# Attention with post-norm and mixture of experts: the projections of queries, keys and values placed in other heads, and the loops written out

## What was changed

The odd products are laid out anew. For pair n (g is the head): q is projected in an odd head g, in turns 0 and 2, for pair g // 2 + 3; k in the even head behind it, in turns 0 and 2, for the same pair; v in turn 5 of an even head (first half) and of the odd head behind it (second half), for the next pair. GpSimd and the swapping DMA treat q and k one after the other, each with semaphores of its own. The loops of all engines, those of the feed-forward part too, are Python loops, so each pass is written out with constants; the slots of `pE` are numbered through all heads, where they were numbered anew after every four. Lines that begin with # name the engine and are no part of the code.

```diff
-ODD = ({0: ("q", 0), 2: ("q", 1), 4: ("k", 0), 6: ("k", 1), 8: ("m", 0)},
-       {2: ("v", 0), 5: ("v", 1), 8: ("m", 0)})
-def odd_products(t, last):
-    if last and t == 3:
-        return {}
-    return {s: x for s, x in ODD[t % 2].items() if not (last and x[0] in ("q", "k"))}
-def is_static(x):
-    return isinstance(x, int)
-def entry(t, s, last):
-    before = sum(len(odd_products(u, last)) for u in range(t))
-    return 16 * t + s + before + sum(1 for u in odd_products(t, last) if u < s)
+def odd_products(g):
+    n = g // 2
+    found = {}
+    if g % 2 == 0:
+        if g == 0:
+            found.update({0: ("q", 0, 2), 2: ("q", 1, 2), 4: ("k", 0, 2), 6: ("k", 1, 2), 10: ("v", 0, 1)})
+        else:
+            if n + 2 < NB * PAIRS:
+                found.update({0: ("k", 0, n + 2), 2: ("k", 1, n + 2)})
+            if n + 1 < NB * PAIRS:
+                found[5] = ("v", 0, n + 1)
+    else:
+        if n + 3 < NB * PAIRS:
+            found.update({0: ("q", 0, n + 3), 2: ("q", 1, n + 3)})
+        if n + 1 < NB * PAIRS:
+            found[5] = ("v", 1, n + 1)
+    if g + 1 < NB * NH:
+        found[8] = ("m", 0, 0)
+    return found
+def count_entries():
+    at = PRO_ENTRIES
+    first = []
+    for g in range(NB * NH):
+        row = []
+        for s in range(16):
+            row.append(at)
+            at += 1 + (s in odd_products(g))
+        first.append(row)
+    return first, at
+ENTRY, ENTRIES = count_entries()
+def entry(g, s):
+    return ENTRY[g][s]
+def odd_entry(kind, half, n):
+    for g in range(NB * NH):
+        for s, x in odd_products(g).items():
+            if x == (kind, half, n):
+                return ENTRY[g][s] + 1
 def slot_free(i):
-    if i >= SLOTS:
-        return i - SLOTS + 1
-    return (-1, 0, -2)[i]
+    return i - SLOTS + 1
...
-            def swap():
+            def swap(k):
                 for r in range(2):
-                    sp.dma_start(qk_swap[64 * r:64 * r + 64, :, :],
-                                 qk_raw[64 - 64 * r:128 - 64 * r, :, :]).then_inc(swap_in, 16)
+                    sp.dma_start(qk_swap[64 * r:64 * r + 64, k, :],
+                                 qk_raw[64 - 64 * r:128 - 64 * r, k, :]).then_inc(swap_in[k], 16)
...
-            def body(j, last=False):
-                base = j * BODY_ENTRIES + PRO_ENTRIES
-                for t in range(4):
-                    n = j * 2 + t // 2
-                    if t % 2 == 0 and not (last and t == 2):
-                        sp.wait_ge(rope_done, n * 2 + 2)
-                        for h in range(2):
-                            if h and not (is_static(j) and j == 0 and t == 0):
-                                sp.wait_ge(e_full, base + entry(t, 0, last))
-                            spread((t // 2 + 1) % 2, h)
-                    if t % 2 == 0 and not last:
-                        sp.wait_ge(e_done, base + entry(t, 7, last))
-                        swap()
-                    for turn, (kind, _) in sorted(odd_products(t, last).items()):
-                        if kind == "m":
-                            sp.wait_ge(e_done, base + entry(t, turn, last) + 2)
-                            maxima(((t + 1) % 4) // 2, (t + 1) % 2)
-                    if is_static(j) and j == 0:
-                        load_later(t)
-            body(0)
-            with sp.Fori(1, BODIES - 1) as j:
-                body(j)
-            body(BODIES - 1, True)
-            sp.wait_ge(e_done, (BODIES - 1) * BODY_ENTRIES + PRO_ENTRIES + entry(2, 0, True))
+            for g in range(NB * NH):
+                n = g // 2
+                if g % 2 == 0 and n + 1 < NB * PAIRS:
+                    for k in range(2):
+                        sp.wait_ge(rope_done[k], n + 1)
+                    for h in range(2):
+                        if h and g:
+                            sp.wait_ge(e_full, entry(g, 0))
+                        spread((n + 1) % 2, h)
+                for turn, (kind, half, to) in sorted(odd_products(g).items()):
+                    if kind in "qk" and half:
+                        sp.wait_ge(rope_done["qk".index(kind)], to - 1)
+                        sp.wait_ge(e_done, entry(g, turn) + 2)
+                        swap("qk".index(kind))
+                    if kind == "m":
+                        sp.wait_ge(e_done, entry(g, turn) + 2)
+                        maxima((g + 1) // 2 % 2, (g + 1) % 2)
+                if g < 4:
+                    load_later(g)
...
             # TensorE
+            for g in range(NB * NH):
+                par, h = g // 2 % 2, g % 2
+                extra = odd_products(g)
+                for s in range(16):
+                    qh, kt = s // 8, s % 8
+                    at = entry(g, s)
+                    if s == 0:
+                        pe.wait_ge(mrow_in, g * 16 + 16)
+                    pe.wait_ge(e_done, slot_free(at))
+                    pe.matmul(pE[:, at % SLOTS, :], k_aug[:, par, h, kt * P:kt * P + P],
+                              q_aug[:, par, h, qh * HALF:qh * HALF + HALF],
+                              start=True, stop=True).then_inc(e_full, 1)
...
+                    def odd_product():
+                        if s in extra:
+                            kind, half, n = extra[s]
+                            slot = (at + 1) % SLOTS
+                            if kind == "m":
+                                pe.wait_ge(max_done, g * KT + 2 * KT)
+                            pe.wait_ge(e_done, slot_free(at + 1))
+                            if kind == "m":
+                                max_tr(slot, (g + 1) % 2)
+                            elif kind == "v":
+                                v_mm(slot, half, n // PAIRS, n % PAIRS)
+                            else:
+                                qk_mm(slot, kind, half, n // PAIRS, n % PAIRS)
...
             # ScalarE
+            for g in range(NB * NH):
+                extra = odd_products(g)
+                for s in range(16):
+                    at = entry(g, s)
+                    if g * 16 + s >= PBUF:
+                        act.wait_ge(pv_done, g * 16 + s - PBUF + 1)
+                    act.wait_ge(e_full, at + 1)
+                    act.activation(prob[:, s % PBUF, :], pE[:, at % SLOTS, :], ACT.Exp,
+                                   scale=SCALE).then_inc(e_done, 1)
+                    if s in extra:
+                        kind, half, n = extra[s]
+                        if kind in "qk" and half == 0:
+                            k = "qk".index(kind)
+                            act.wait_ge(cos_done[k], n - 1)
+                            act.wait_ge(swap_in[k], n * 32)
+                            act.wait_ge(bcol_done[k], n - 1)
+                        if kind == "v" and half == 0 and n > 1:
+                            act.wait_ge(pv_done, (g - 1) * 16 + 16)
+                        if kind == "m":
+                            act.wait_ge(mrow_in, g * 16 + 16)
+                        act.wait_ge(e_full, at + 2)
+                        evac((at + 1) % SLOTS, kind, half, n % 2)
...
             # GpSimd
-            def rotate(n, first):
-                for k in range(2):
-                    if not first:
-                        pool.wait_ge(e_done, (n - 2) * (BODY_ENTRIES // 2) + PRO_ENTRIES + entry(0, 3 + 4 * k, False))
-                    pool.tensor_tensor(qk_cos[:, k, :], qk_raw[:, k, :], cos[:], ALU.mult).then_inc(cos_done, 1)
-                pool.tensor_copy(bcol[:], bqk[:, :, bass.ds((n + 1) % PAIRS, 1)]
-                                 .rearrange("p k o -> p (k o)")).then_inc(bcol_done, 1)
-                pool.wait_ge(swap_in, n * 32 + 32)
-                for k in range(2):
-                    pool.tensor_tensor(qk_swap[:, k, :], qk_swap[:, k, :], sin[:], ALU.mult).then_inc(sin_done, 1)
-                if first:
-                    for h in range(2):
-                        pool.wait_ge(aug_in[h], 32)
-                else:
-                    for h in range(2):
-                        pool.wait_ge(aug_in[h], n * 48 - 16)
-                for k in range(2):
-                    pool.wait_ge(cos_done, (n - 1) * 2 + 1 + k)
-                    pool.wait_ge(sin_done, (n - 1) * 2 + 1 + k)
-                    pool.tensor_tensor(qk_rope[:, k, :], qk_cos[:, k, :], qk_swap[:, k, :],
-                                       ALU.add).then_inc(rope_done, 1)
+            def rotate_cos(n, k):
+                if n > 1:
+                    pool.wait_ge(rope_done[k], n - 1)
+                    pool.wait_ge(e_done, odd_entry("qk"[k], 1, n) + 1)
+                pool.tensor_tensor(qk_cos[:, k, :], qk_raw[:, k, :], cos[:], ALU.mult).then_inc(cos_done[k], 1)
+                pool.tensor_copy(bcol[:, k:k + 1], bqk[:, k, (n + 1) % PAIRS:(n + 1) % PAIRS + 1]).then_inc(bcol_done[k], 1)
+            def rotate_sin(n, k):
+                pool.wait_ge(swap_in[k], n * 32 + 32)
```

(186 more changed lines are left out.)

20 lines of the change are left out of this document (8 added, 12 removed).

## The computation

```python
# x: 4 x 1024 x 128 (bf16); 16 heads of 64
q, k, v = x @ Wq.T + bq, x @ Wk.T + bk, x @ Wv.T + bv     # split into heads
q, k = q * cos + rotate_half(q) * sin, k * cos + rotate_half(k) * sin
attn = softmax(q @ k.T / 8)                               # 1024 x 1024 for each of 64 heads
x = layernorm(x + (attn @ v) @ Wo.T + bo)
shared = silu(x @ w1.T) * (x @ w2.T) @ w3.T               # hidden 512
gates = sigmoid(x @ router.T) * (mask of the top 2 of 8, chosen with a bias)
routed = sum over experts e of (silu(x @ a_e.T) * (x @ b_e.T) * gates_e) @ c_e.T   # hidden 128
out = layernorm(x + shared + routed)
```

## Baseline

| | before |
|---|---|
| time, median of 3 (us) | 965.85 (965.68 to 966.56) |
| profiled execution: its time / its span (us) | 965.88 / 964.0 |
| TensorE matmul busy | 904.6 us (94%) |
| VectorE busy | 859.0 us (89%) |
| ScalarE busy | 735.7 us (76%) |
| GpSimd busy | 489.6 us (51%) |
| instruction queues q8 and q14 | 18 and 21 packets, 0.29 and 0.16 MB |

### Profiler output for the unedited kernel

The page is one execution under the profiler, slowest core; times in us unless marked ns, Lnnn a source line. Parts: engine busy times, 40 slices in busy tenths (PEclk is TensorE's granted clock), DMA queues, the critical chain, the costliest instruction groups (busy, mean ns, idle before and its releaser), DMA issues.

```text
span 964.0 us, 27784 instructions
## 1 busy us (share of the span) xinstructions
PE 904.6 (94%) x8425; PEld 578.4 (60%) x8425; DVE 859.0 (89%) x1423; ACT 735.7 (76%) x1415; POOL 489.6 (51%) x321
## 2 busy tenths in 40 slices
PE   3999999999999999999999999999989799999895
PEld 0355555555555555555555555555567668998785
DVE  5999999999999999999999999999836599999797
ACT  2599999999999999999999999999976533333230
POOL 2677666767776676777667767766242100000001
PEclk9999999999999999999999999999999899999998
DMA  5332221221112122111221211122000000000000
GB/s 152 102 106 62 57 55 44 55 55 44 44 46 63 45 48 61 44 44 44 57 53 44 66 44 44 44 54 56 8 29 1 1 1 12 13 11 12 12 12 23
DMA packets 21561, 42.47 MB, mean 44 GB/s; under 512 B 7443, under 2 KB 11539, under 8 KB 21395
## 3 DMA queue, kind: packets, MB, share of 16 engines
q1 hardware_dynamic: 21522, 42.01, 17.9%
HBM read 6.08 MB, written 2.10 MB: 8 GB/s over the span
## 4 chain that ended last, share of the span: by engine, by line
PE 59%; DVE 22%; issue 10%; ACT 7%; DMA 1%; POOL 1%; DVEq 1%; SPq 0%; ACTq 0%; POOLq 0%
DVE nmax L678 17%; PE ring L353 14%; PE pE L433 14%; PE pO L381 8%; ACT prob L946 6%; PE pE L606 4%; PE ring L606 4%; PE pE L619 3%; PE ring L619 3%; PE pO L619 3%; PE pE L361 2%; PE ring L508 2%; PE pE L367 1%; PE pE L515 1%; DVE arena L791 1%
## 5 line engine op out<-in xcount | busy, mean ns | idle before, releaser
L678 DVE TENSOR_REDUCE nmax<-ring 128x1 bf16<-128x1024 f32 x512 | 596.8, 1213 | 14.6 <-PE ring L353 14.6
L946 ACT ACTIVATE prob<-pE 128x512 bf16<-128x512 f32 x1024 | 550.3, 613 | 36.4 <-PE pE L433 29.1
L433 PE MATMUL pE<-qk_aug 128*128 128x512 bf16 x1024 | 372.0, 382 | 6.0
L353 PE MATMUL ring<-qk_aug 128*128 128x512 bf16 x1024 | 310.0, 385 | 18.6 <-DMA qk_aug<-qk_rope 8.6
L381 PEld LDWEIGHTS pO<-vt,prob 128*128 128x128 bf16 x4096 | 215.8, 98 | 115.9 <-ACT prob L946 0.6
L381 PE MATMUL pO<-vt,prob 128*128 128x65 bf16 x4096 | 249.7, 193 | 0.4 <-ACT prob L946 0.4
L1022 POOL TENSOR_TENSOR arena<-o_sum,recip 128x512 f32 (+1 forms) x64 | 66.9, 1045 | 187.6 <-DVE recip L690 187.6
L1036 POOL TENSOR_TENSOR qk_swap<-qk_swap,sin 128x1024 bf16<-128x1024 bf16 x62 | 130.3, 2124 | 34.7 <-DMA qk_swap<-qk_raw 34.7
L353 PEld LDWEIGHTS ring<-qk_aug 128*128 128x128 bf16 x1024 | 91.2, 97 | 93.9 <-DVE nmax L678 45.6
L1030 POOL TENSOR_TENSOR qk_cos<-qk_raw,cos 128x1024 bf16<-128x1024 bf16 x62 | 130.3, 2122 | 17.1 <-DVE qk_rope L673 13.9
L1046 POOL TENSOR_TENSOR qk_rope<-qk_cos,qk_swap 128x1024 bf16<-128x1024 bf16 x62 | 130.4, 2126 | 0.0
(11 more groups left out here) (107 smaller groups left out, 871.5 us busy)
## 6 DMA issues: line engine op xcount, KB each, us to landing
qk_swap<-qk_raw SPq DMA_DIRECT2D x64, 256.0 KB, 3.6
qk_aug<-qk_rope SPq DMA_DIRECT2D x128, 128.0 KB, 2.3
out_dram<-arena SPq DMA_DIRECT2D x8, 256.0 KB, 2.3
raw_w<-in_w_upT SPq DMA_DIRECT2D x4, 384.0 KB, 3.8
qk_aug<-nmax_t SPq DMA_DIRECT2D x64, 2.0 KB
xtok<-in_xtok SPq DMA_DIRECT2D x1, 1024.0 KB
qk_aug<-qk_aug SPq DMA_DIRECT2D x62, 2.0 KB, 1.9
xT<-in_xT SPq DMA_DIRECT2D x1, 768.0 KB, 6.3
```

The lines of the kernel that those rows point to most:

```text
L353: mm = pe.matmul(ring[:, r, half * 512:half * 512 + 512], q_aug[:, par, h, q * P:q * P + P], k_aug[:, par, h, half * 512:half * 512 + 512] ...
L433: pe.matmul(pE[:, at % SLOTS, :], k_aug[:, par, h, kt * P:kt * P + P], q_aug[:, par, h, qh * HALF:qh * HALF + HALF], start=True, stop=True ...
L678: dve.tensor_reduce(nmax[:, hp, q:q + 1], ring[:, r, :], AX.X, ALU.max, negate=True).then_inc(max_done, 1)
L946: act.activation(prob[:, s % PBUF, :], pE[:, at % SLOTS, :], ACT.Exp, scale=SCALE).then_inc(e_done, 1)
```

## Expected

With three engines nearly full in attention, VectorE's standstills were taken as the bound; 18 us from smoother projections plus 1 us from written-out loops, off 965.85 us, gave 947 us, range 934 to 961 us.

## Measured

Run time went down by 2.4%.

| | before | after |
|---|---|---|
| time, median (us) | 966.2 (965.68 to 968.42, 4 runs) | 943.39 (942.69 to 944.93, 4 runs) |
| ratio of after to before | | 0.9762, 95% interval 0.9742 to 0.9782 |
| span of the profiled execution (us) | 964.0 | 943.1 |
| instructions of all kinds | 27784 | 22737 |
| instruction queues q8 and q14, packets | 18 and 21 | 67 and 43 |

What follows compares the result with a forecast made beforehand.

Steps and rivals of the forecast that it cites:

- What bounds attention: Attention, about 40 to 700 us: VectorE's standstills where ScalarE is overfull count; a smoother order brings at most 35 us.
- 18 us from the new places: Attention: spreading the projections evenly over both heads saves 0.6 us a pair over 30 pairs, 18 us.
- the listed waits, 1.16 us a pair: VectorE, 200 to 600 us: 15.9 us before output copies plus 6.2 before row maxima, over 19 pairs.
- the remainder at 0.55 us: Attention: VectorE waiting expected to remain after the change, about 0.55 us a pair instead of 1.16.
- the first two rounds with an evacuation swallowed: Each attention head: its two remaining rounds with an evacuation cost no waiting, as now; the v half behind them costs some.
- 1 us for the written-out loops: Attention: constant addresses for TensorE's projection weight loads, mostly hidden, and score slots no longer restarting bring 1 us.
- The single stall: Feed-forward stage, bound by matmuls: one issue wait of 2.7 us may go or stay; nothing counted.
- The other side: Each second pair and feed-forward group: instruction fetch stalls of 2.7 us, 62 us, about 1009 us; chance of slower 0.13.
- 980 us for one wait every four pairs: Milder case of straight code stalling for instructions: one 2.7 us wait every four pairs leaves about 980 us.

## Afterwards

### Why the time of the prediction was right and its sum was not

The main cause of the 22.8 us is the writing out of the loops behind attention. With these alone written out the kernel took 952.9 us where the kernel before took 965.6: 12.7 us. The new places of the projections, with what hangs on them, bring 8 us: with all loops written out and the projections in their old places the kernel took 951.4 us, the changed one 943.4. Measured as ratios to the kernel before, which took 965.6 us beside the one and 966.2 beside the other, it is 9 us. The loops of attention bring 1 to 2 us: 952.1 us with all loops written out against 952.9 with only those behind attention is within the intervals, and their traces differ by 1.5 us between the first and the last head.

Some words for what follows. VectorE computes one reciprocal for each head, so the starts of the reciprocals time the heads. A round is two turns; in a round with an evacuation ScalarE also copies half a projection out of `pE`. Listed waits are the idle times long enough for the profile to name.

- **What bounds attention.** The prediction said that VectorE's idle time bounds what a smoother order can bring, and that this idle time stands where ScalarE is overfull. The place was right: idle times of 0.33 and 0.45 us stand behind the third and fourth round with an evacuation and vanish when two of the four move to the other head.
- **18 us from the new places.** This is the step that failed, by its size. It took the listed waits, 1.16 us a pair, as if all that left the list would come back as time, and put the remainder at 0.55 us. The list did fall to 0.42 us a pair, further than forecast, and from 1.02 us in the kernel with old places and all loops written out. But between that kernel and the changed one, a typical pair fell by 0.12 us only (21.08 to 20.96), and by 0.17 us on average, 4.4 us over 26 pairs. The rest of the listed time did not come back; it looks as if it had turned into waits too short for the list: three row maxima in a row took 3.64 us where they had taken 3.44, and VectorE's busy time a pair rose from 20.0 us before to 20.4 after for the same instructions. Nor are the first two rounds with an evacuation swallowed: heads at the end, without projections of q and k, take 9.79 us, and every head with two of them and a half of v 10.48. Outside these 26 pairs the last seven heads take 0.8 us less, and the first reciprocal comes 1.2 us earlier (49.79 to 48.63); that may be chance, as kernels with the same code up to there differ by 1.4 us. The traces of these two differ by 6.2 us in all, the timed runs by 8: the traced run of the changed kernel was its slowest (944.93 us, 1.5 above the median).
- **Smoothness as such.** With all projections of a pair in its even head a typical pair took 21.18 us, with the old places 21.08, evenly spread 20.96; the kernels took 953.4, 951.4 and 943.4 us. A projection costs most of its time wherever it stands; only about 0.1 us a pair depends on each of these steps in evenness.
- **1 us for the written-out loops.** This is the other step that failed. The prediction looked for the effect of loops in attention, where it is indeed 1 to 2 us, and said of the feed-forward part that it is bound by matmuls and that its stall may go or stay. It counted nothing for the output projection between the two. There a group of four tiles took 6.7 us with loops and 5.2 without. In the loop TensorE runs a register operation of 46 ns before each short transpose, and eight transposes took 0.78 us where they take 0.61 with constants. Right behind the branch back of TensorE's loop (208 ns) they started 0.57 us later and took 1.13 us, so about 1.1 us of the 1.5 stand there. How much of that is the branch and how much the computing of addresses and wait counts behind it, no run tells. With TensorE's loops alone written out a group took 5.62 us and 5.1 us of this stage came back; with all others' but not TensorE's, 0.9 us; with all, 8.1. So TensorE's is the larger part, and 2.1 us come only when both sides are free of it.
- **The single stall.** The wait of 2.7 us for issue in the feed-forward part was a real cost of 4 us: one group took 25.81 instead of 21.87 us. It stands right behind the branch that closes VectorE's loop, stayed when only TensorE's loops were written out (25.98 us), and went when those of VectorE, ScalarE and GpSimd were. By the Trainium skill's page "Runtime: NRT & Kernel Launch", section "Instruction fetch mechanics", a taken branch to code that is not in the window of instructions held by the engine has to wait for a fetch, while straight code is fetched ahead; the trace agrees in so far as VectorE issued nothing for 2.72 us behind the branch of 56 ns, and for 1.61 us one instruction later. That the stall is a fetch, and not something else of the branch, no run here shows. VectorE's 13 branches back in attention had no such stall, its next instruction came within 0.16 us; the trace has 94 of its instructions in a pass there and 356 in a pass of the feed-forward loop.
- **The other side.** The prediction feared that straight code would stall for its instructions all the time, up to 62 us. (Its 980 us for one wait every four pairs does not follow: 30 / 4 waits of 2.7 us are 20 us, which gives 967.) The instruction queues carried 110 packets instead of 39, 1.45 MB instead of 0.45, and the traces show only some heads longer, by 0.1 to 0.4 us and one by 0.9: with the old places and all loops written out a pair took 21.15 us on average against 21.08 typically, 2 us over 26 pairs. Their cause was not tested.
- **The slots numbered through** were worth nothing that can be measured: 951.4 against 952.05 us, within the intervals.

So the forecast of 947 us was near 943 by luck: 18 us claimed for the places (8 came) and 1 us claimed for the loops (about 14 came) add up to nearly the true sum.

Open: how the 8 us divide among the places of the projections, GpSimd's order and the separate swaps. This wasn't tried.

### What to carry to other kernels

When a change touches every stage, go through every stage of the profile, also the ones it seems to leave alone: here 12.7 of 22.8 us came from loops that the description named last, and rows of the trace hinted at them beforehand (TensorE's weight loads for the transposes waited 2.6 us for issue from 716 to 760 us). In this kernel a loop cost most where TensorE ran short transposes with a register operation before each and right behind its branch back, and once 4 us behind a branch back of VectorE; in attention, whose instructions are longer, it cost 1 to 2 us in 660. Listed waits were an upper bound of the gain, not the gain: look at the step between equal instructions before and after, since a wait can go on below what the list shows.

### What the runs showed of the hardware

- A feed-forward group behind VectorE's branch back lost 4.0 us (25.81 against 21.87 us), while the sequencer's branch itself took 56 ns. TensorE's own branches back in that part took 208 and 215 ns, with no such stall. The loops of attention, with 13 branches back on each of most engines, cost all together 1 to 2 us.
- Transposes of 0.22 us with a register operation of 46 ns before each started 0.13 us apart behind the branch ((1.13 - 0.23) / 7) and 0.056 us apart with constants ((0.61 - 0.22) / 7). All loops of the output projection together stretched it by a fifth: 45.2 against 37.1 us.
- VectorE's busy time is no measure of its work: the same instructions showed 20.0 us a pair before (377.36 / 400 x 21.22) and 20.4 after (387.95 / 400 x 20.99), with the pair shorter. An instruction that starts right behind its forerunner overlaps it in the records (two row maxima in 2.32 us), one that waits shows 1.22 us.
- The granted clock of the changed kernel was 0.75 from 23 to 47 us, between its two levels of 1.2 and 2.4 GHz on average, where it was 1.00 before from 24 to 48 us. It came without the change too: the kernel with only TensorE's loops behind attention written out has the old code up to there, and its clock was 0.83 from 24 to 48 us. The changed kernel's first reciprocal still came 0.8 us earlier than before.
